# Another order of calls on four engines in a four-layer graph network

### What is the reference?

```python
def reference(x, adj, ...):
    def _L0_gnn_ref(x, mask, ...):      # conv branch, distance branch, GRU
        h = relu(bn1(conv1d(xT, conv1_w, 0)))
        h = bn2(conv1d(h, conv2_w, 8))                      # 17 taps
        x_conv = transpose(relu(h + xT))
        s = x @ w_se.T + b_se
        A = exp(-squared_distance(s, s)) * mask
        x_nmp = einsum('bnm,bmd->bnd', A, relu(x @ w_msg.T + b_msg))
        gi = concatenate([x_conv, x_nmp]) @ w_ih.T + b_ih
        gh = x @ w_hh.T + b_hh
        r = sigmoid(gi_r + gh_r); z = sigmoid(gi_z + gh_z)
        nn_ = tanh(gi_n + r * gh_n)
        return (1.0 - z) * nn_ + z * x
    def _L1_gnn_ref(...):               # attention of 4 heads with an edge term, then x + agg + bias
        scores = leaky_relu(s_left[i] + s_right[j] + adjacency * we, 0.2)
        attn = softmax(where(adjacency > 1e-05, scores, NEG)); agg = attn @ h
        return leaky_relu(node_features + agg + bias, negative_slope=0.5)
    def _L2_gnn_ref(...):               # the first 25 nodes only: two graph convolutions in 5 groups
        out_g = _graph_conv(relu_graph_conv(x_g, adj_g, W1[g], b1[g]), adj_g, W2[g], b2[g])
        fused[idx] += softmax(fusion_w)[g] * out_g
    def _L3_gnn_ref(...):               # attention of 4 heads, no edge term
        e = leaky_relu(e_i + e_j, 0.2); attn = softmax(where(adj > 0, e, NEG_INF))
        return attn @ h
    x = _layernorm(x + _L0_gnn_ref(x, adj, ...))
    x = _layernorm(x + _L1_gnn_ref(x, adj, ...))
    x = _layernorm(x + _L2_gnn_ref(x, adj, ...))
    x = _layernorm(x + _L3_gnn_ref(x, adj, ...))
    return x
```

### What was edited?

The same calls are made with the same arguments; their order on TensorE, ScalarE, GpSimd and VectorE differs, and so which waits an engine meets first. The diff, cut:

```diff
@@ -530,11 +530,12 @@
                 mm.then_inc(adj_turned, 1)
+            scores0(0)
             conv1(0)
-            scores0(0)
-            messages(0)
             conv1(1)
             scores0(1)
+            messages(0)
+            messages(1)
             conv2(0, 0, 5)
             pe.wait_ge(const_ready, N_CONST)
             distance(0, 0)
@@ -542,61 +543,58 @@
             conv2(0, 5, 9)
             distance(0, 2)
             distance(0, 3)
-            score_weights()
             distance(1, 0)
             distance(1, 1)
             conv2(0, 9, 13)
             conv2(0, 13, TAPS)
+            aggregate(0)
             distance(1, 2)
             distance(1, 3)
-            aggregate(0)
             gates_x(0)
             gates_conv(0)
             gates_last(0)
-            messages(1)
+            score_weights()
+            aggregate(1)
+            transpose_y(0)
             conv2(1, 0, 3)
             conv2(1, 3, 5)
-            turn_adjacency()
-            transpose_y(0)
-            aggregate(1)
             conv2(1, 5, 7)
-
             pe.wait_ge(exp_done, NT * B)
             transpose_x(g1, 0, 0, gat_bank[0])
             conv2(1, 7, 9)
             conv2(1, 9, 11)
-            conv2(1, 11, 13)
-
+            turn_adjacency()
             pe.wait_ge(gp_step, 3)
             project(g1, 0, 0, gat_bank[1])
             project(g1, 0, 1, gat_bank[0])
             pe.wait_ge(adj_step, 8)
             left_row(g1, 0, 0, gat_bank[2])
             left_row(g1, 0, 1, gat_bank[3])
+            turn_max(g1, 0, gat_bank[0])
+            conv2(1, 11, 13)
+            conv2(1, 13, 15)
+            conv2(1, 15, TAPS)
             pe.wait_ge(g1.proj_sb, 1)
             left_row(g1, 0, 2, gat_bank[1])
-            turn_max(g1, 0, gat_bank[0])
-            conv2(1, 13, 15)
             spread_max(g1, 0, gat_bank[0])
-            pe.wait_ge(g1.t_ready, 1)
-            left_row(g1, 0, 3, gat_bank[0])
-            conv2(1, 15, TAPS)
             gates_x(1)
             gates_conv(1)
             gates_last(1)
+            pe.wait_ge(g1.t_ready, 1)
+            left_row(g1, 0, 3, gat_bank[0])
             mask_sums(g1, 0, 2)
+            mask_sums(g1, 0, 1)
...
             l2_out(0, bank_c, bank_d)
             mask_sums(g1, 1, 3)
             mask_sums(g1, 1, 0)
             mask_sums(g1, 1, 2)
             mask_sums(g1, 1, 1)
+            head_sums(g1, 1, 0)
             head_sums(g1, 1, 1)
-            head_sums(g1, 1, 0)
+            pe.wait_ge(og_step, 3)
+            transpose_x(g3, 0, 0, bank_c)
+            transpose_x(g3, 0, 1, bank_d)
             head_sums(g1, 1, 2)
             head_sums(g1, 1, 3, last=True)
-
-            pe.wait_ge(og_step, 3)
-            transpose_x(g3, 0, 0, bank_c)
-
+            project(g3, 0, 0, bank_c)
+            project(g3, 0, 1, bank_d)
...
             transpose_x(g3, 1, 1, bank_d)
+            mask_sums(g3, 0, 1)
             project(g3, 1, 0, bank_c)
             project(g3, 1, 1, bank_d)
-
             pe.wait_ge(og_step, 4 + 3)
             left_row(g3, 1, 0, bank_a)
             turn_max(g3, 1, bank_d)
-            head_sums(g3, 0, 3, last=True)
-            spread_max(g3, 1, bank_d)
             pe.wait_ge(og_step, 4 + 3)
             left_row(g3, 1, 1, bank_b)
+            spread_max(g3, 1, bank_d)
+            mask_sums(g3, 0, 3)
+            head_sums(g3, 0, 1)
+            head_sums(g3, 0, 0)
+            head_sums(g3, 0, 2)
+            head_sums(g3, 0, 3, last=True)
             pe.wait_ge(g3.proj_sb, 3)
             left_row(g3, 1, 2, bank_c)
             pe.wait_ge(g3.t_ready, 3)
             left_row(g3, 1, 3, bank_d)
+            mask_sums(g3, 1, 1)
             mask_sums(g3, 1, 3)
             mask_sums(g3, 1, 0)
             mask_sums(g3, 1, 2)
-            mask_sums(g3, 1, 1)
+            head_sums(g3, 1, 1)
             head_sums(g3, 1, 0)
-            head_sums(g3, 1, 1)
             head_sums(g3, 1, 2)
             head_sums(g3, 1, 3, last=True)
@@ -793,23 +785,23 @@
             warm_up()
             round_weights(0)
+            score_rows(0)
+            relu_h(0)
             round_weights(1)
-            relu_h(0)
-            score_rows(0)
+            relu_h(1)
             score_rows(1)
-            relu_h(1)
+            exp_distance(0, 0)
             round_weights(2)
-            round_weights(3)
-            exp_distance(0, 0)
             exp_distance(0, 1)
+            fusion_exps()
             exp_distance(0, 2)
             exp_distance(0, 3)
+            round_weights(3)
             exp_distance(1, 0)
             exp_distance(1, 1)
+            round_nm(0)
             exp_distance(1, 2)
-            fusion_exps()
             exp_distance(1, 3)
-            round_nm(0)
             gate_hn(0)
             gate_r(0)
             gate_z(0)
@@ -821,19 +813,19 @@
             steep_scores(g1, 0, 0, gat_bank[2])
             steep_scores(g1, 0, 1, gat_bank[3])
             steep_scores(g1, 0, 2, gat_bank[1])
-            steep_scores(g1, 0, 3, gat_bank[0])
+            exps(g1, 0)
             gate_hn(1)
-            exps(g1, 0)
             gate_r(1)
             round_xy(g1, 0)
             gate_z(1)
             candidate(1)
+            steep_scores(g1, 0, 3, gat_bank[0])
             round_x(g1, 1, 0, bank_a)
             projection(g1, 1, 0, bank_a)
             projection(g1, 1, 1, bank_b)
...
@@ -856,8 +848,8 @@
             projection(g3, 1, 0, bank_c)
             projection(g3, 1, 1, bank_d)
             exps(g3, 1)
+            steep_scores(g3, 1, 0, bank_a)
             round_xy(g3, 1)
-            steep_scores(g3, 1, 0, bank_a)
             steep_scores(g3, 1, 1, bank_b)
             steep_scores(g3, 1, 2, bank_c)
             steep_scores(g3, 1, 3, bank_d)
@@ -922,25 +914,25 @@
             constants()
             norm_roots()
-            degree_roots()
             mask_exps(0)
             mask_exps(1)
             rstd(ln0, 0, 0)
-            add_bias(0)
+            degree_roots()
             weight_y(g1, 0)
             split_xy(g1, 0)
             rstd(ln0, 1, 0)
-            add_bias(1)
+            add_bias(0)
             rstd(ln1, 0, 0)
             weight_y(g1, 1)
...
@@ -1341,68 +1333,68 @@
             we_col, no_edge = we[:, 0:1], zero1[:, 0:1]
             round_x(0)
+            rest_x(0)
+            split_weights(0)
             norm_scales()
-            rest_x(0)
             norm_shifts()
-            split_weights(0)
             round_x(1)
-            split_weights(1)
             rest_x(1)
             round_h(0)
             rest_h(0)
+            split_weights(1)
             distance_sides(0)
-            messages(0)
-            relu_messages(0)
-            adjacency_degrees()
             distance_sides(1)
             split_weights(2)
+            fusion_weights()
+            make_mask(0)
+            messages(0)
+            messages(1)
+            relu_messages(0)
+            relu_messages(1)
+            residual_conv(0)
             split_weights(3)
-            adjacency_rows()
-            projection_weights()
+            relu_conv(0)
+            rest_conv(0)
+            make_minus_mask(0)
+            split_nm(0)
             round_h(1)
             rest_h(1)
-            fusion_weights()
-            residual_conv(0)
-            relu_conv(0)
-            rest_conv(0)
-            make_mask(0)
-            make_minus_mask(0)
-            split_nm(0)
-            make_mask(1)
-            make_minus_mask(1)
-            fusion_softmax()
             gru_hidden(0)
             gru_candidate(0)
             gru_update(0)
             gru_new(0)
             gru_out(0)
-            messages(1)
-            relu_messages(1)
-            adjacency_turned()
             y_stats(0)
             norm_moments(ln0, 0, 0)
+            adjacency_degrees()
             norm_apply(ln0, 0, 0, y_tile, graphs[0].x_in)
-            split_nm(1)
+            projection_weights()
             split_xt(g1, 0, 0, gat_bank[0])
+            adjacency_rows()
+            fusion_softmax()
+            adjacency_turned()
             largest(g1, 0)
             thresholds(g1, 0, 0)
             thresholds(g1, 0, 1)
             spread_diagonal(g1, 0, gat_bank[0])
-            relative(g1, 0, gat_bank[0])
-            negative_factor(g1, 0, we_col)
             mask_steep(g1, 0, 0)
-            mask_steep(g1, 0, 1)
+            make_mask(1)
             residual_conv(1)
             relu_conv(1)
             rest_conv(1)
+            make_minus_mask(1)
+            relative(g1, 0, gat_bank[0])
+            mask_steep(g1, 0, 1)
+            split_nm(1)
+            negative_factor(g1, 0, we_col)
+            weight_x(g1, 0)
             mask_steep(g1, 0, 2)
-            mask_steep(g1, 0, 3)
-            weight_x(g1, 0)
             gru_hidden(1)
             gru_candidate(1)
             gru_update(1)
             gru_new(1)
             gru_out(1)
+            mask_steep(g1, 0, 3)
```

(147 more changed lines are left out.)

4 lines of the change are left out of this document (1 added, 3 removed).

### Where does the old version spend its time?

One profiled execution on the slowest core, in us unless ns is written; L12 is line 12 of the kernel. 1 busy time (PEld: TensorE's weight loads), 2 busy tenths in 40 slices (PEclk: granted clock), 3 DMA queues, 4 the chain that ended last, 5 costly groups with the idle time before them and its releaser, 6 DMA issues.

```text
span 167.7 us, 2905 instructions; the slowest of 8 cores (164.8 to 167.7 us)
## 1 busy us (share of the span) xinstructions
PE 135.7 (81%) x1109; PEld 107.8 (64%) x1109; DVE 113.5 (68%) x295; ACT 72.0 (43%) x131; POOL 51.8 (31%) x60
## 2 busy tenths in 40 slices
PE   0459999994999999992896998999798999909900
PEld 0138788652875886662895696697597798709900
DVE  1359899999876413868459707677874376796593
ACT  3161844121300229983002393481268286199500
POOL 6200289932003300035231016240155041256012
PEclk9999999999999999999598555699955799975985
DMA  5899981000000000000000000000000000000013
GB/s 139 234 236 352 308 227 32 4 0 0 0 0 0 0 4 2 0 0 0 0 4 0 4 0 2 0 4 0 2 4 0 0 4 0 0 0 4 4 33 94
DMA packets 5460, 7.12 MB, mean 42 GB/s; under 512 B 314, under 2 KB 3653, under 8 KB 5446
## 3 DMA queue, kind: packets, MB, share of 16 engines
q1 hardware_dynamic: 5446, 6.93, 14.5%
HBM read 6.40 MB, written 0.52 MB: 41 GB/s over the span
## 4 chain that ended last, share of the span: by engine, by line
PE 41%; DVE 28%; ACT 13%; DMA 6%; SPq 4%; issue 3%; POOL 2%; POOLq 0%; ACTq 0%; DVEq 0%
ACT big L767 10%; DMA adj<-in_adj 6%; PE gat_ps L467 6%; PE gat_ps L458 3%; PE bank_a L494 2%; PE bank_d L494 2%; PE bank_b L504 2%; PE bank_c L504 2%; PE bank_c L361 2%; PE bank_b L293 2%; PE bank_b L295 2%; PE bank_b L294 2%; SPq L254 2%; DVE gpf L1312 1%; DVE w_lo L959 1%
## 5 line engine op out<-in xcount | busy, mean ns | idle before, releaser
L879 POOL TENSOR_SCALAR rs<-mv 128x1 f32<-128x1 f32 (+3 forms) x14 | 4.8, 342 | 54.1 <-DVE mv L1070 54.1
L293 PE MATMUL bank_b<-rounded,w_hi 128*128 128x512 f32 x37 | 16.1, 436 | 2.7 <-DVE w_lo L959 2.7
L467 PE MATMUL gat_ps<-early,big 128*128 128x66 f16 x512 | 17.5, 196 | 0.1
L467 PEld LDWEIGHTS gat_ps<-early,big 128*128 128x128 fp8e5 x512 | 17.1, 100 | 0.5 <-DVE big L1149 0.5
L458 PE MATMUL gat_ps<-early,minus_mask 128*128 128x132 f16 x128 | 11.3, 258 | 7.0 <-POOL early L893 7.0
L458 PEld LDWEIGHTS gat_ps<-early,minus_mask 128*128 128x128 fp8e5 x128 | 10.2, 115 | 8.6 <-issue 8.5
L294 PE MATMUL bank_b<-rounded,w_hi 128*128 128x512 f32 x37 | 15.1, 409 | 0.0
L295 PE MATMUL bank_b<-rounded,w_lo 128*128 128x512 f32 x37 | 15.1, 407 | 0.0
L887 POOL TENSOR_TENSOR early<-early 128x512 f32<-128x512 f32 x4 | 5.1, 1286 | 30.7 <-ACT early L751 30.7
L873 POOL TENSOR_TENSOR big<-big 128x512 f32<-128x512 f32 x8 | 12.9, 1642 | 3.9 <-ACT big L710 3.9
L1149 DVE TENSOR_TENSOR big<-big,mask 128x512 uint32<-128x512 uint32 x16 | 10.8, 682 | 4.8 <-ACT big L767 4.8
(11 more groups left out here) (335 smaller groups left out, 330.8 us busy)
## 6 DMA issues: line engine op xcount, KB each, us to landing
big<-in_adjT SPq DMA_DIRECT2D x2, 1024.0 KB, 13.4
l_w<-in_l_w SPq DMA_DIRECT2D x2, 640.0 KB
wf<-in_weights SPq DMA_DIRECT2D x2, 576.0 KB, 10.7
early<-in_xT SPq DMA_DIRECT2D x2, 256.0 KB, 4.6
wf<-in_weights SPq DMA_DIRECT2D x1, 512.0 KB, 9.1
out<-early SPq DMA_DIRECT2D x4, 128.0 KB, 1.8
gat_w<-in_gat_w SPq DMA_DIRECT2D x1, 264.0 KB, 13.8
wf<-in_weights SPq DMA_DIRECT2D x1, 192.0 KB, 3.1
```

What stands on the lines that cost most here:

```text
L293: pe.matmul(out, w(wc, 0), hi, start=first, stop=False)
L467: mm = pe.matmul(gat_ps[:, it, h * XY:(h + 1) * XY], m.s[:, h, jt, it * P:(it + 1) * P], part[:, jt, h, :], start=False, stop=(jt == NT - ...
```

### What were the times without the change?

| | |
|---|---|
| time, median of 3 runs | 170.49 us (169.13 to 172.8) |
| profiled execution: span of its slowest core | 167.7 us (cores 164.8 to 167.7) |
| TensorE busy | 135.7 us, 81% |
| VectorE busy | 113.5 us, 68% |
| ScalarE busy | 72.0 us, 43% |
| GpSimd busy | 51.8 us, 31% |
| chain that ended last | PE 41%, DVE 28%, ACT 13%, DMA 6% |

### Faster or slower?

Faster: a run takes 10.2% less time than it did.

The changed kernel takes 152.98 us (median of 5 runs, 152.34 to 157.79) against 171.09 us before (169.13 to 173.1): a ratio of 0.898, 95% interval 0.885 to 0.910. That is 18 us less where 4.5 were forecast. In some executions the cores of one die have a lower granted clock than the others and the time is some per cent longer, so the ratios leave these out. In the profiled execution the span of the slowest core is 150.5 us (cores 145.0 to 150.5).

What follows compares the result with a forecast made beforehand. TensorE, busy 135.7 of 167.7 us, was taken to bound the kernel, later sharing the path with VectorE and ScalarE. Terms -2 - 1 + 2 - 2 - 2 + 0.5 = -4.5 us gave 166.0 us from 170.49, range 161.5 to 171.5.

Steps and rivals of the forecast that it cites:

- The start: At the kernel's start, scores0's wait of 2.7 us for w_lo behind norm_scales shrinks as its producer moves forward: -2 us.
- The new gap of 4 to 7 us before turn_adjacency: TensorE waits for projection weights (7.7 us) and adjacency rows (about 4 us of VectorE) against some 7.5 us of conv2 taps.
- a net loss of 2 us: First layer to first attention: the new gap, partly paid by a shorter split_xy wait, with graph 0's earlier y: +2 us.
- The wait that was to pay for that gap: Mask sums' 4.2 us wait for split_xy shrinks, as exponentials stand behind three heads of steep scores instead of four.
- The gates: In the gates, waits of up to 1.7 us for xc_lo shrink as its producer moves forward: -1 us.
- The later part: Graph 1's first attention onward: transposes ahead -2 us, last attention's steep heads earlier -2 us, graph 0's head sums back +0.5 us.
- transposes moved ahead: Graph 1's first and graph 0's second attention: transposes go ahead of the last head sums and quotients: -2 us.
- round_xy behind the first steep head: Last attention: round_xy (0.91 us) follows the first steep head, negatives (0.77 us) follow negative_factor; ScalarE sets the end: -2 us.
- head sums moved back: Last attention: graph 0's head sums come later, costing some 0.5 us.
- The strongest way to the other side: Full 7 us gap, then taps and gates at lower clock, head 3 delaying first attention: +8 us, 174 us; slower 0.17.

### Why the time fell four times as far as forecast

The main cause of the measured 18 us is the new order of the first layer and of graph 0's first attention. With the new order there and the old one behind it, the kernel took 159.44 us (ratio 0.922), some 13 us less. With only the rest in the new order it took 167.2 us (0.976). Two things in that early part are shown by putting them back alone: a start with shorter waits and fewer slow matmuls (5.5 us), and VectorE's instructions moved away from GpSimd's products (3.5 us). TensorE is busy nearly without a pause from 12 to 65 us, so whatever let it start sooner, run at its high clock sooner, or skip a wait there came out at the end almost whole.

- **The start, forecast at 2 us, was worth 5.5 us.** The prediction took the wait of 2.7 us for w_lo and nothing else. With the start alone put back the changed kernel took 158.44 us against 152.98. Up to the first tap of conv2(0), TensorE's waits were 3.0 us longer there, and the same matmuls ran 3.4 us longer at the lower clock level; it began 1.2 us sooner. The 512-column matmuls follow each other at 0.43 us until about 18.6 us in that kernel, and until about 10 us in the changed one. The rows were in the trace of before, 0.43 us at 17.12 us and 0.23 us at 19.39 us. The forecast has no term for them, and the granted clock of the profile's page, 1.00 from the start, doesn't show them. The Trainium skill, "TensorE: Matmul & The Clock Gate", section "What's actually happening", says that "the default state is throttled, and activity releases the throttle". This case agrees in the main: with seven matmuls on zeros put into the pauses of the old start, seven of eight cores had the fast spacing by 14.7 us rather than from 16.8 us on. The eighth didn't, and that kernel took 157.87 us, as the time is that of the slowest core.

- **The new gap of 4 to 7 us before turn_adjacency, forecast at a net loss of 2 us, did not come.** This was the worst step. On the slowest core of the changed kernel TensorE waited for nothing between 10 and 66 us. The forecast priced projection_weights at the 7.7 us that it took before, as if that were its own cost. It took 2.6 us in its new place. Before, it ran beside GpSimd's products of the adjacency: the two copies of 128x128 took 1.3 us each, and in the new place, where GpSimd had no such product, 0.2 us each. With projection_weights moved back alone, the copies that met the products took 2.54 us for the two again, and those in GpSimd's pause ran at their short times. In a kernel with the old order up to graph 0's gates the seven met GpSimd idle in their old place, and took 2.6 us: it is not the place, but what runs beside it. The adjacency rows, 2.7 us before, took 0.6 us. The Trainium skill, "SBUF — State Buffer", section "Who interferes with whom", has a rule for it: a VectorE copy, cast or tensor_scalar can enter a mode with two ports and then contends with GpSimd for a shared pair; whoever issues first has the pair for the whole instruction, and the other is blocked. The traces agree for GpSimd's products of 128x512 (a cast of 128x272 took 1.21 us beside them and 0.30 us without).

- **The wait that was to pay for that gap was smaller.** The prediction let the mask sums of the first attention wait 4.2 us for split_xy. That wait stood in the last attention. In the first one it was 2.9 us before and is 1.5 us in the changed kernel.

- **The gates, forecast at 1 us, were worth more.** The prediction counted 1 us of the wait for xc_lo (1.7 us). With only projection_weights back ahead of graph 0's residual, cores of about equal clock took 3 to 4 us more (154 against 150.3 us): TensorE's new waits were 2.8 us, all of graph 0's GRU stood behind them, and transpose_y(0) began 3.2 us later.

- **The order of ScalarE and of graph 1's gates** was part of that same forecast loss of 2 us. From graph 1's last gate matmul to graph 0's last head sum the changed kernel takes 9.7 us, and the one before took 12.5 us. The exps now come before the fourth steep head, and TensorE's two waits here fell from 3.9 to 2.1 us. The rest is TensorE's granted clock, for which the prediction has no term here either: before, it fell to the lower level at about 80 us, in the middle of these sums, and in the changed kernel the sums end at 75 us with the clock still at 1.00. By the same matmuls in both traces this cost 1.6 us before (an estimate: 2.0 against 1.1 us for sixteen mask sums, 4.4 against 3.9 us for the head sums, and a transpose). Against that, 0.7 us of the fourth left_row now lies in this stretch. The share of about 3 us is read from the two traces. It was not tried alone, so how it divides between order and clock is argued and not shown.

- **The later part was about right.** The prediction summed 2 + 2 - 0.5 = 3.5 us for transposes moved ahead, for round_xy behind the first steep head, and for head sums moved back. With only the later part in the new order the kernel gained 4.2 us ((1 - 0.976) x 171, 2.6 to 5.8 us by the interval). From project(g3, 1) to the end the changed kernel takes 24.9 us, and the one before took 27.0 us; ScalarE's last steep head ends 14.8 us behind that call and not 16.7 us, as the prediction had the mechanism. TensorE's wait of 4.2 us and its slow mask sums behind it (3.8 us at a granted clock of 0.50, now 2.1 us at 1.00) stood beside ScalarE's chain.

By measured terms: start 5.5, projection weights 3.5, later part 4.2, and 4 to 5 us that remain for the rest of the early part, of which the middle's 3 us are one piece and some 1 to 2 us are not accounted for; 18 us in all. The strongest way to the other side, a long gap with a low clock behind it and a slow head 3, needed the gap, and that rested on the contended durations.

### What carries over to other kernels?

Before a duration is moved with its instruction, look at what ran beside it: on VectorE, an instruction beside GpSimd's products of 128x512 took up to eight times its own time (4.35 us against 0.54 us), so price it by the same shape elsewhere in the trace with GpSimd idle. Read TensorE's clock at the start from the distance between equal matmuls, not only from the granted clock, and value a pause there by the slow matmuls behind it too. Take each wait from the timeline with its time, so that one of the last stage isn't booked in the first. Where one engine is busy almost without a pause for fifty microseconds, as here, gains on it add up and reach the end. If a hybrid of two orders is to measure a share, its engines' orders must still fit together.

### What did the runs show of the hardware?

- The moment at which the fast matmul spacing begins differs from core to core in one execution of one program: 9.6 to 14.5 us over eight cores in the changed kernel. With the pauses filled it was 8.8 to 14.7 us on seven cores and 18.6 us on one that had worked without a pause for 9 us.
- VectorE's tensor_scalar of 128x512 took 4.35 us beside GpSimd's products and 0.54 us without them. Even instructions on 25 partitions grew: the scaling of the 25x250 adjacency rows took 1.47 us before and 0.41 us after.
- Not each GpSimd instruction did this. Beside one on 25x10 (45.07 to 47.02 us) two copies of 128x128 took 0.35 us, and in the kernel before two tensor_scalars of 128x512 took 0.54 us each beside such a one (19.80 to 21.88 us). In a kernel with the old order up to graph 0's gates a tensor_scalar took 1.58 us beside it (22.38 to 24.46 us). Why is open.
- In one execution of the changed kernel three cores, at a mean granted clock of 0.94 to 0.96, took 145.0 to 145.4 us, and the five others, at 0.89 to 0.92, took 149.9 to 150.5 us.
- A 5 KB transfer behind large ones landed at different times on different cores: VectorE waited up to 1.6 us for it in the kernel before, and 2.4 us in a kernel with the old order up to graph 0's gates.
